# A fused attention and expert kernel on one core: value projections one slot later, and the last back transposes of a step behind the gate products of their slot

## The diff under test

PE makes the value projections of the next image in slots 12 to 15 in place of 11 to 14. Slot 13 has two of the six halves as before; slot 11 has none of them now, slot 12 two, slot 14 one and slot 15 one. DVE adds the last third of the values in slot 16, behind the normalisation of the rows that feed the experts, in place of ahead of it in slot 15. In slot 18 PE does the gate products first and the two back transposes behind them; in all other slots the back transposes stay.

```diff
@@ -905,14 +905,14 @@
                             dve.wait_ge(pv_done, (b1 - 1) * G)
                         add_v(0, 0)
                         add_v(1, 2)
-                    if proj and k == 15:
-                        add_v(2, 4)
                     if tail and k == 15:
                         dve.wait_ge(rstd_ready, b + 3)
                         if b0 >= 1:
                             dve.wait_ge(scattered, b0 * 96)
                             dve.wait_ge(x2T_done, b0)
                         normalise(hr, NT, lambda j: rows[:, 0, j, 0:D], rows0_ready)
+                    if proj and k == 16:
+                        add_v(2, 4)
                     if inp and k == 16:
                         dve.wait_ge(rstd_ready, b + 3)
                         if b2 >= 1:
@@ -1045,6 +1045,13 @@
                                    wv_sb[:, a, :], start=(a == 0), stop=(a == C - 1))
                     if w and a == C - 1:
                         mm.then_inc(v_done, 1)
+
+                def heads_back(wv, vp):
+                    pe.wait_ge(ctx_q_ready, wv * 2 + 2)
+                    for c in range(C):
+                        mm = pe.transpose(o_bank[:, vp, c * WIN:(c + 1) * WIN], ctx_q[:, c * P:(c + 1) * P],
+                                          ident[:, :])
+                    mm.then_inc(headT_done, 1)
 
                 for k in range(G):
                     if att:
@@ -1102,13 +1109,8 @@
                                            start=False, stop=(j == NT - 1), skip_group_check=True)
                         mm.then_inc(prefix_done, 1)
                     v = (k - 7) // NG
-                    if (k - 7) % NG == 3 and ((att and v >= 0) or (tail and v < 0)):
-                        wv, vp = b * NW + v, (par + v) % 2
-                        pe.wait_ge(ctx_q_ready, wv * 2 + 2)
-                        for c in range(C):
-                            mm = pe.transpose(o_bank[:, vp, c * WIN:(c + 1) * WIN], ctx_q[:, c * P:(c + 1) * P],
-                                              ident[:, :])
-                        mm.then_inc(headT_done, 1)
+                    if (k - 7) % NG == 3 and k != 18 and ((att and v >= 0) or (tail and v < 0)):
+                        heads_back(b * NW + v, (par + v) % 2)
                     if proj and k == 0:
                         pe.wait_ge(xn_ready, b1 * 3 + 3)
                         if b1 >= 3:
@@ -1153,20 +1155,20 @@
                         elif tail2:
                             pe.wait_ge(prefix_read, b9 * 2 + 2)
                         out_proj(2)
-                    if proj and k == 11:
+                    if proj and k == 12:
                         pe.wait_ge(qk_ready, b1 * 4 + 4)
                         if tail:
                             pe.wait_ge(h2_ready, b0 * NT + 2)
                         v_proj(0, 0, 0, 0)
                         v_proj(0, 0, 0, 1)
-                    if proj and k == 12:
+                    if proj and k == 13:
                         v_proj(0, D, 2, 0)
-                    if proj and k == 13:
                         v_proj(0, D, 2, 1)
+                    if proj and k == 14:
                         if tail:
                             pe.wait_ge(h2_ready, b0 * NT + NT)
                         v_proj(1, 0, 4, 0)
-                    if proj and k == 14:
+                    if proj and k == 15:
                         v_proj(1, 0, 4, 1)
                     if tail and k == 17:
                         pe.wait_ge(rows0_ready, b0 * 3 + 3)
@@ -1184,6 +1186,8 @@
                                 mm = pe.matmul(gate_out[0:n, j * E:(j + 1) * E], x2T[:, a, t0:t0 + n], gate_sb[:, a, :],
                                                start=(a == 0), stop=(a == C - 1))
                         mm.then_inc(logits_done, 1)
+                    if att and k == 18:
+                        heads_back(b * NW + 2, par)
                     v = (k - 5) // NG
                     if (k - 5) % NG == 3 and ((att and v >= 0) or (tail and v < 0)):
                         wv, vp = b * NW + v, (par + v) % 2
```

## What the kernel has to compute

```python
h = clip(sum(abs(conv2x2(x))), 0, 1)            # 16 images of 256 rows x 256
h = concatenate([h, take(txt_weight, x_txt)])   # + 77 text rows: 333 rows an image
xn = layernorm(h)
q, k, v = xn @ Wq + bq, xn @ Wk + bk, xn @ Wv + bv        # 16 heads of 16
# windows of 128 rows at stride 64 (here 5 an image, the last one at the end):
scores = qw @ kw.T / 4 + pos_bias; probs = softmax(scores); ow = probs @ vw
ctx = (sum of ow over the windows) / (how many windows cover the row)
h = h + ctx @ Wo + bo
# experts: layernorm, softmax gate over 8 experts, the best two by token
h = h + sum_over_2_experts(score * (silu(x2 @ w1[e]) * (x2 @ w3[e])) @ w2[e])
```

## Baseline

| what | value |
|---|---|
| time, median of 3 runs | 1300.64 us (1297.23 to 1300.83) |
| the profiled execution: own time, span | 1297.95 us, 1296.0 us |
| busy in the span: PE, DVE, ACT, POOL | 89%, 65%, 54%, 46% |
| busy in 452 to 488 us, one step's length: PE, DVE, ACT, POOL | 34.58, 32.49, 32.74, 26.05 of 36 us |
| granted clock of PE in that stretch | 1.00 |
| ACT L659 idle for the transposes of PE (L1070), 200 to 760 us | 30.4 us, 52 times |
| PE L1059 idle for the transfers into the stacks, 200 to 760 us | 0.4 us, once |

### One profiled run, no edit

The page is one execution under the profiler, slowest core; times in us unless marked ns, Lnnn a source line. Parts: engine busy times, 40 slices in busy tenths (PEclk is TensorE's granted clock), DMA queues, the critical chain, the costliest instruction groups (busy, mean ns, idle before and its releaser), DMA issues.

```text
span 1296.0 us, 34357 instructions
## 1 busy us (share of the span) xinstructions
PE 1152.3 (89%) x10510; PEld 949.5 (73%) x10511; DVE 840.4 (65%) x4259; ACT 704.9 (54%) x1976; POOL 593.9 (46%) x750
## 2 busy tenths in 40 slices
PE   1385999999999999999998719999999999999996
PEld 0263767666666767666676519999999999999995
DVE  4372998899889888989888653444444444444442
ACT  0194999999999899999999601111111111111110
POOL 6551576567665676566654432322232332233232
PEclk9697999999999999999999859999999999999998
DMA  3794664457554764456543171332333233323322
GB/s 102 159 245 115 133 136 108 106 136 155 116 109 110 145 148 100 109 135 133 128 90 85 33 241 30 50 49 49 45 49 49 45 49 49 49 45 49 49 46 32
DMA packets 98394, 123.31 MB, mean 95 GB/s; under 512 B 15544, under 2 KB 87416, under 8 KB 95192
## 3 DMA queue, kind: packets, MB, share of 16 engines
q1 hardware_dynamic: 75880, 89.96, 30.9%
q0 software_dynamic: 18576, 24.47, 11.9%
q10 hardware_dynamic: 3808, 7.34, 2.0%
HBM read 69.35 MB, written 46.07 MB: 89 GB/s over the span
## 4 chain that ended last, share of the span: by engine, by line
PE 67%; ACT 7%; DMA 7%; POOL 6%; DVE 6%; issue 4%; SPq 2%; POOLq 0%; DVEq 0%; ACTq 0%
PE s_bank L1218 13%; PE t_bank L1218 13%; PE o_bank L1233 12%; PE m_bank L1038 6%; PE t_bank L1070 5%; DMA qk_parts<-parts_flat 4%; PE o_bank L1086 4%; ACT probs L666 4%; PE s_bank L1059 3%; PE m_bank L1032 3%; DVE probs L783 3%; PE m_bank L1207 2%; PE o_bank L1109 1%; PE m_bank L1184 1%; PE m_bank L1044 1%
## 5 line engine op out<-in xcount | busy, mean ns | idle before, releaser
L666 ACT ACTIVATE probs<-probs,neg_max 128x128 f32<-128x128 f32 x1280 | 402.1, 396 | 0.0
L783 DVE CUSTOM_DVE_ANT_0 probs<-s_bank,nbias 128x128 f32<-128x128 f32 x1280 | 294.2, 286 | 95.0 <-PE s_bank L1059 91.1
L705 ACT ACTIVATE v_all<-s_bank 128x512 f32<-128x512 f32 x91 | 54.4, 598 | 285.8 <-PE s_bank L1218 265.8
L1070 PE MATMUL t_bank<-ident,probs 128*128 128x128 f32 x1280 | 195.0, 275 | 0.2 <-ACT probs L666 0.2
L659 ACT ACTIVATE probsT<-t_bank 128x512 f32<-128x512 f32 x240 | 142.3, 593 | 56.0 <-PE t_bank L1070 53.8
L1233 PE MATMUL o_bank<-stacks,v_all 128*128 x728 | 172.3, 380 | 0.3 <-issue 0.2
L618 POOL DMA_INDIRECT out_dram<-wq_sb,nbias x46 | 75.4, 1640 | 194.1 <-DVE wq_sb L987 180.8
L1059 PE MATMUL s_bank<-stacks 96*128 96x128 bf16 x1280 | 126.4, 221 | 38.2 <-DMA stacks<-qk_parts 38.0
L618 POOL DMA_INDIRECT out_dram<-wk_sb,nbias x45 | 73.1, 1624 | 175.6 <-DVE wk_sb L987 172.7
L1059 PEld LDWEIGHTS s_bank<-stacks 96*128 96x128 bf16 x1280 | 93.4, 99 | 81.7 <-DMA stacks<-qk_parts 39.8
L993 DVE TENSOR_TENSOR v_all<-v_all,t_bank 128x512 f32<-128x512 f32 x91 | 62.6, 688 | 129.4 <-PE t_bank L1218 129.4
(11 more groups left out here) (159 smaller groups left out, 2001.8 us busy)
## 6 DMA issues: line engine op xcount, KB each, us to landing
stacks<-qk_parts SPq DMA_DIRECT2D x192, 166.5 KB
qk_parts<-parts_flat SPq DMA_DIRECT2D x192, 83.2 KB
nbias<-expert_slots SPq DMA_DIRECT2D x91, 129.0 KB
w_sb<-in_L_ffn_w_dram ACTq DMA_DIRECT2D x14, 512.0 KB
v_all<-v_all SPq DMA_DIRECT2D x64, 96.0 KB
x_here<-in_x_dram SPq DMA_DIRECT2D x16, 256.0 KB
out_dram<-h_res SPq DMA_DIRECT2D x16, 256.0 KB
stacks<-in_L_ffn_w_dram SPq DMA_DIRECT2D x8, 512.0 KB
```

The source lines that it names most:

```text
L666: ins = act.activation(seg, seg, ACT.Exp, bias=neg_max[:, r, i:i + 1], scale=-1.0)
L783: ins = dve.tensor_tensor_reduce(probs[:, r, i * WIN:(i + 1) * WIN], s_bank[:, k % 2, i * WIN:(i + 1) * WIN], nbias[:, h, :], 1.0, BIG, AL ...
L1070: mm = pe.transpose(t_bank[:, (k - 3) % 2, i * WIN:(i + 1) * WIN], probs[:, r, i * WIN:(i + 1) * WIN], ident[:, :])
```

## Expected

PE was taken to bound the attention loop, so only its idle time could change. Gains of 0.4 and 0.16 less 0.2 gave about 0.36 us a step over 15 steps: 1300.6 - 5.6 = 1295 us, range 1286 to 1304 us.

## Timing with the edit

New time over old: 0.9953, so close to no change.

| | before | after |
|---|---|---|
| median | 1300.58 us (1297.06 to 1301.45, 7 runs) | 1293.28 us (1290.99 to 1295.08, 7 runs) |
| ratio, this against before | | 0.9953, 95% interval 0.9938 to 0.9967: 6.1 us |
| profiled execution: own time, span | 1297.95, 1296.0 us | 1295.08, 1293.2 us |
| busy: PE, DVE, ACT, POOL | 89, 65, 54, 46% | 89, 65, 55, 46% |

The kernel became 0.47% faster. The ratio is an average over all seven runs of each kernel and gives 6.1 us; the two medians lie 7.3 us apart. The two profiled executions differ by 2.9 us only: that of before is one of its quicker ones, that of after is its slowest.

What follows compares the result with a forecast made beforehand.

Steps and rivals of the forecast that it cites:

- The wait of the raw transposes for ACT is filled by a half projection, 0.4 us a step: Slots 11 to 16: ACT is released earlier and one half projection fills most of PE's 0.84 us wait; about 0.4 us gained a step.
- The new order of slot 18 brings 0.16 us a step, by itself: Slot 18: with gate products first PE starts 0.16 us earlier and the back transposes no longer wait; 0.16 us a step.
- The late addition costs 0.2 us a step: Last third of the values, added behind the rows' normalisation, which often waits for POOL; row transposes need it: 0.2 us lost.
- Net 0.36 us a step over 15 steps: Attention loop: about 0.36 us net a step over 15 steps with both neighbours, 5 to 6 us, felt one for one.
- PE busy for 34.6 of 36 us of a step: Attention loop: PE busy for about 34.6 of 36 us, ACT and DVE close behind; only PE's idle time can change.
- The strongest way to slower: DVE, filling its wait for the roots less well, delays slots 16 and 17, 1308 us: Slots 16, 17: late DVE starves ACT, then PE, by 0.5 us a step more than gained; 1308 us; chance of slower 0.19.

## Review

### Why the prediction was right in its total, and where a step of it missed

The forecast was 1295 us, from 5 to 6 us of gain; measured were 1293.28 us, a ratio of 0.9953 (0.9938 to 0.9967), 6.1 us. In the loop, one step of 20 slots for each image, PE does in each slot the scores, transposes and products of a window's group of heads and, between them, small pieces of other images. The change has three parts: value projections one slot later on PE, the last third of the values added on DVE behind the rows' normalisation (the late addition), and in slot 18 the gate products ahead of the back transposes (the new order). The main cause is a pair: the value projections moved into the slot ahead of PE's wait for ACT, and the gate products moved ahead of the back transposes, where they fill a wait for DVE. With the projections alone the kernel was slower by 0.28% (0.12 to 0.44%), with the order alone it did not change (ratio 0.9997, 0.9986 to 1.0008), and with the two together it was faster by 0.34% (0.18 to 0.51%). The full change, with the late addition as well, has 0.47% (0.33 to 0.62%), but its median, 1293.28 us, is that of the pair, 1293.31 us: that the late addition adds anything is not shown.

- *The wait of the raw transposes for ACT is filled by a half projection, 0.4 us a step.* Right: slot 16 fell from 2.53 to 2.00 us, by 0.53, in every kernel with the moved projections, while slots 11, 12 and 15 cancel. The sum of the waits there fell from 15.6 to 8.0 us. The size was 0.13 too small.
- *The new order of slot 18 brings 0.16 us a step, by itself.* This is the step that failed. It took, in one step of the kernel before, the moment at which the gate's operand was ready and the moment at which the back transposes began, and made their distance the worth of the order. Alone it gave 0.02 us of slot 18 and no time: PE waited 0.47 us for ACT's copy of the gate's operand in place of 0.57 us for DVE's data. Of the 0.16 us, 0.06 were a reading error, for a start was compared with a readiness, and PE starts the gate products too only 0.06 us after their operand is ready. Another 0.08 us went because the two pieces and the way to the next scores take 1.44 us in the new order and 1.36 in the old. With the projections and the late addition in place it gave 0.63 us (slot 18 3.19 without, 2.56 with it), and the kernel went from 1302.77 to 1293.28 us. Its worth hangs on how PE stands to DVE and ACT at that slot, which the other parts change.
- *The late addition costs 0.2 us a step.* Wrong in size, and not one number either. The 0.2 us were worked out from nothing; they leaned on DVE's waits for the roots, 6.3 us in all, of which a single wait made 4.0. Alone it lengthened slots 17 and 18 by 0.29 us together and the kernel by 0.33%. In the full change slot 17 grew by 0.83 us, four times the forecast, by PE's wait for this addition (0.81 us in one step read from the timeline); but that wait stands where the next one would have stood: with the addition early slot 17 fell to 1.75 us, slot 18 grew by 0.55 and slot 19 by 0.26, and the time was no better (ratio 0.9966 against 0.9953, intervals overlapping).
- *Net 0.36 us a step over 15 steps.* (That is 5.4 us; 5.6 were taken off.) The mean of twelve steps fell from 41.34 to 40.98 us, by just 0.36, but the two means hold different shares of steps at the lower clock. The medians of slots 16 to 18 give 0.26 (0.53 - 0.83 + 0.56), 3.9 us over 15 steps. So the total agrees by luck: two of its three terms were off by factors of 3.5 and 4 and their errors largely cancelled (0.53 + 0.56 - 0.83 against 0.4 + 0.16 - 0.2), and the rest is about what the clock gave, for which the forecast had no term. A sum of terms that each hold only in the others' presence deserved less trust than it got.
- *PE busy for 34.6 of 36 us of a step.* The share was right (517.3 of 540 us from 150 to 690 us in the kernel before, 96%), the length was not: a step is 41.3 us.
- *The strongest way to slower: DVE, filling its wait for the roots less well, delays slots 16 and 17, 1308 us.* Half of the place was right (slot 17, not slot 16, which became shorter in every kernel with the moved projections), and the direction was real, though not in this combination: the wait for the roots grew from 6.3 to 11.2 us, and with the old order of slot 18 the moved projections and the late addition made the kernel 0.34% slower, 1303 us. What the prediction did not see is that the new order is the guard against it.
- *No word of the clock.* With the projections alone PE waited 1.1 to 1.5 us at once in slot 18 and behind five of these waits ran at 1.2 GHz for 3 to 7 us; four steps with such stretches lasted 42.1 to 43.6 us, the others 40.7 to 41.4. That is why that kernel was slower than before, although its twenty median slots sum to the same (41.24 against 41.25 us): its mean granted clock was 0.958 over twelve executions, against 0.964 in those of the kernel before. What the gate products fill in slot 18 can thus be worth more than its length: with the projections in place the new order shortened slots 18 and 19 by 0.41 us together, 6 us over 15 steps, and the time by 0.62%, 8 us.

How much of the 6.1 us is the clock can be estimated, but is not shown. The mean granted clock was 0.964 to 0.968 in the seven executions of the kernel after (mean 0.9666) and 0.959 to 0.967 in 57 of the kernel before (mean 0.9638). Among those of the kernel before, an execution whose clock was 0.001 lower took 0.9 to 1.0 us longer. By that, 2 to 3 us of the gain came with the clock, an estimate; the 3.9 us of the median slots are about the rest. What stays open is why the full change keeps the clock up (0.9666) better than the pair alone (0.962) at the same time.

### What to carry to other kernels

Where three engines are each busy for 90% of a loop, filling one wait on the busiest engine may only bring it sooner to its next one; look at the next two waits downstream and see whether something can be put ahead of them. Parts of such a change don't add up: one that is worth nothing alone may be what makes the other pay, so try them together before dropping one. Work that does not depend on the thing waited for belongs ahead of a long wait, not behind it. And compare like with like: here 0.16 us between one piece's readiness and another's start shrank to 0.02 us of gain once the start of each (0.06 us behind its data) and the length of the two pieces in the new order were counted.

### What the runs showed of the hardware that was not expected

With the value projections moved and nothing else, a wait of TensorE of 1.46 us for VectorE, 5 us behind one of 0.32 us (0.74 of 2 us busy in the stretch that holds the long one), was followed by nearly 7 us at a granted clock of 0.50, 1.2 GHz; in the kernel with the full change, a stretch with 2.91 of 4 us busy ended in the same, though no wait in the 6 us ahead of the fall was longer than 0.47 us. The Trainium skill, "TensorE: Matmul & The Clock Gate", section "HAM oscillation — how this bites in real kernels", tells of matmul loops whose waits for transfers throttle the array again and again; the trace with the moved projections agrees in kind, at a granted clock of 0.50 five times in twelve steps, with waits for another engine (VectorE) in place of transfers.
